# Where each add of a tile's sums waits: on the add itself, not ahead of its address operation

**Trace summary.** One profiled execution on the slowest core, in us unless ns is written; L12 is line 12 of the kernel. 1 busy time (PEld: TensorE's weight loads), 2 busy tenths in 40 slices (PEclk: granted clock), 3 DMA queues, 4 the chain that ended last, 5 costly groups with the idle time before them and its releaser, 6 DMA issues. The chain is left out here.

```text
span 7142.8 us, 170601 instructions
## 1 busy us (share of the span) xinstructions
PE 5323.4 (75%) x50340; PEld 4102.1 (57%) x50340; DVE 4449.4 (62%) x14708; ACT 1931.1 (27%) x6234; POOL 4382.2 (61%) x4479
## 2 busy tenths in 40 slices
PE   5788899888887788888889887556744664576676
PEld 2677777655554565655566655456724563464564
DVE  8888888888985566666666644444344445444444
ACT  2333344444442233344455522100000000100000
POOL 0777777777772577777777775455425552462562
PEclk9555555677776799999988898777867787788788
DMA  3555556666662444444445533457824585674673
GB/s 81 144 151 154 161 170 178 191 197 203 218 221 85 112 109 109 106 121 116 129 143 154 155 89 64 147 201 266 306 93 174 216 322 185 194 247 154 208 257 126
DMA packets 491040, 1188.90 MB, mean 166 GB/s; under 512 B 224849, under 2 KB 259023, under 8 KB 461781
## 3 DMA queue, kind: packets, MB, share of 16 engines
q1 hardware_dynamic: 282778, 678.93, 27.8%
q0 software_dynamic: 167936, 262.17, 16.2%
q10 hardware_dynamic: 40032, 244.07, 8.8%
HBM read 916.33 MB, written 265.18 MB: 165 GB/s over the span
## 5 line engine op out<-in xcount | busy, mean ns | idle before, releaser
L578 POOL DMA_INDIRECT node_arrays<-tab,gather_ids x3920 | 3828.2, 977 | 1689.5 <-issue 1444.7
L1000 PE MATMUL bank<-node_arrays 128*128 128x147 bf16 (+5 forms) x3528 | 710.3, 377 | 255.5 <-ACT node_arrays L952 248.1
L1789 PE MATMUL bank<-node_arrays 128*64 128x72 f32 (+3 forms) x13720 | 698.9, 271 | 192.9 <-DMA node_arrays<-inc 161.0
L1789 PEld LDWEIGHTS bank<-node_arrays 128*64 128x64 f32 x13720 | 675.0, 164 | 202.0 <-DMA node_arrays<-inc 89.7
L1833 DVE TENSOR_TENSOR node_arrays<-node_arrays,bank 128x3 f32 (+5 forms) x2352 | 377.2, 160 | 539.0 <-issue 103.0
L1531 PEld LDWEIGHTS bank<-identity,node_arrays 128*80 128x80 f32 x3136 | 397.3, 164 | 547.8 <-DMA node_arrays<-tab,gather_ids 451.5
L578 POOL DMA_INDIRECT edge_weights<-tab,gather_ids x512 | 484.3, 946 | 368.7 <-issue 281.1
L1013 PE MATMUL bank<-onehot,node_arrays 128*128 128x64 f32 x3136 | 665.9, 382 | 43.1 <-ACT onehot L966 37.2
L1556 DVE TENSOR_SCALAR node_arrays<-node_arrays,window_node_ids 64x512 f32<-64x512 int32 x392 | 202.5, 516 | 781.4 <-PE bank L1531 426.4
L1000 PEld LDWEIGHTS bank<-node_arrays 128*128 128x128 bf16 x3528 | 412.6, 133 | 435.9 <-ACT node_arrays L952 248.0
L1013 PEld LDWEIGHTS bank<-onehot,node_arrays 128*128 128x128 f32 x3136 | 599.1, 285 | 90.4 <-ACT onehot L966 54.4
(11 more groups left out here) (273 smaller groups left out, 7997.9 us busy)
## 6 DMA issues: line engine op xcount, KB each, us to landing
node_arrays<-inc SPq DMA_DIRECT2D x52, 2352.0 KB
node_arrays<-inc SPq DMA_DIRECT2D x60, 1764.0 KB
node_arrays<-in_dst_rows SPq DMA_DIRECT2D x784, 128.0 KB
node_arrays<-tab,gather_ids POOLq DMA_INDIRECT x3936
inc<-node_arrays ACTq DMA_DIRECT2D x36, 1176.0 KB
node_arrays<-inc SPq DMA_DIRECT2D x28, 1400.0 KB
node_arrays<-inc SPq DMA_DIRECT2D x28, 1344.0 KB, 8.6
node_arrays<-inc SPq DMA_DIRECT2D x12, 2940.0 KB
```

Source lines behind the costliest of these rows:

```text
L578: nc.gpsimd.indirect_dma_start(rows[:, u * J + j, :], None, table, bass.IndirectOffsetOnAxis(ap=m.idx[:, u, j:j + 1], axis=0)).then_inc(ga ...
L1000: last = nc.tensor.matmul(build_banks[j][:, 0:g.stretch.width], scaled[g.b][:, j, k, :], mark[:, g.b, j, 0:g.stretch.width], start=(k == 0 ...
L1789: last = nc.tensor.matmul(out, buf.table[:, t, :], inc[:, :, t, :], start=(t < 2), stop=(t >= NT - 2))
```

**Timings so far.**

| | before |
|---|---|
| time, median of 3 (lowest to highest) | 7134.53 us (7113.81 to 7160.23) |
| profiled execution, its time / its span | 7144.57 us / 7142.8 us |
| granted TensorE clock, mean | 0.777 |
| busy: PE / PEld / DVE / ACT / POOL | 75% / 57% / 62% / 27% / 61% |
| adds of layer 2 (L1833) | x2352, 377.2 us busy, 539.0 us idle before them |
| adds of layer 3 (L2308) | x1792, 293.9 us busy, 326.8 us idle before them |
| layer 2's dense sums, first to last add | 4521.9 to 5978.6 us, with the work between its two passes |
| layer 3's, the same | 6139.3 to 7077.2 us |

**Reference program.**

```python
# layer 2, twice (gcn_conv)
norm = dinv[src] * ew * dinv[dst]
msg = norm[:, None] * h[src]
agg = jax.ops.segment_sum(msg, dst, num_segments=num_nodes)
...
# layer 3, twice (_ngcf_conv)
norm = jax.lax.rsqrt(deg_out[src] * deg_in[dst])
h_src = x[src]
h_dst = x[dst]
msg = (h_src @ W1 + h_src * h_dst @ W2) * norm[:, None]
agg = jax.ops.segment_sum(msg, dst, num_segments=n_nodes)
return x @ W1 + agg
```

**Modification.** The wait for the add before (`chain` at least `k`) moves from an instruction of its own ahead of the add's address operation onto the add instruction. Nothing else differs.

```diff
@@ weighted_sums, layer 2 @@
                 for k in range(last + 1):
                     if k and k % 12 == 0:
                         places = window_bases(nc, v, m.tile_i, old.tile(k), 12)
+                    at = ds(places[k % 12], win)
+                    add = nc.vector.tensor_tensor(m.E[:, at], m.E[:, at], m.ps[2 + old.h][:, k * win:(k + 1) * win], ALU.add)
+                    add.then_inc(chain, 1)
                     if k:
-                        v.wait_ge(chain, k)
-                    at = ds(places[k % 12], win)
-                    nc.vector.tensor_tensor(m.E[:, at], m.E[:, at], m.ps[2 + old.h][:, k * win:(k + 1) * win],
-                                            ALU.add).then_inc(chain, 1)
+                        add.wait_op(chain, k, "sem-ge")
@@ stored_sums, layer 3 @@
-                    if k:
-                        v.wait_ge(chain, k)
                     at = ds(places[k % 16], win)
                     add = nc.vector.tensor_tensor(m.E[:, at], m.E[:, at], m.ps[2 + old.h][:, k * win:(k + 1) * win], ALU.add)
+                    if k:
+                        add.wait_op(chain, k, "sem-ge")
                     if k < last:
                         add.then_inc(chain, 1)
```

**Estimate beforehand.** It took VectorE's adds to set the pace in layer 2's narrow steps and layer 3, memory in layer 2's wide steps. Gains of 77 and 102 us made 179, less some 30 gave 150 us, so 6985 us, range 6885 to 7080.

**Effect.** The kernel now needs 4.0% less time.

The changed kernel took 6848.13 us (median of 4 runs, 6831.82 to 6865.53) against 7136.88 us of the kernel before in the same series: ratio 0.9596, 95% interval 0.9556 to 0.9635, so 289 us or 4.0% less.

A forecast was written before the change was run, and what follows sets the result against it.

The forecast's parts named there:

- the size of what the wait held back: Dense sums, layers 2 and 3: 57 ns of address operation per add moves under the add before; pitch near 245 ns.
- the signal itself: Between dense adds of layers 2 and 3: about 84 of the 141 ns is signal and stays after the change.
- The list of stretches that would gain: Layer 2's narrow steps, 1,344 adds, about 77 us; layer 3, 1,792 adds, about 102 us; layer 2's wide steps about nothing.
- The deduction of 30 us for contention: Some 30 us off 179: gathers and incidence share DMA engines; TensorE or address loads hold a few batches; leaves 150 us.
- the widest narrow step: Layer 2's narrow steps: the widest moves more bytes in a shorter batch, one reason for the 30 us deduction.
- best case: Dense adds: all of the 141 ns but a small remainder goes, 100 ns an add on 2,700 adds, gain 270 us.
- The strongest case against a gain: VectorE's queue: address resolved only at dispatch or kept behind the waiting add; 7135 or 7150 us; within 1% 0.12, slower 0.02.

**Why the gain was right in kind and nearly twice the size forecast.**

**The main cause.** A wait that VectorE's queue keeps ahead of an add's address operation holds back three things in a row: 39 ns from the end of the add before to the start of the address operation, 57 ns of address operation, and 47 ns from its end to the start of the add, 143 ns in all. With the wait on the add, the next address operation starts 14 ns after the add before has started and runs under it, and 35 ns lie between two adds. Each add comes 108 ns sooner: the pitch, from the start of one add to the start of the next, fell from 301 to 193 ns in layer 2 and from 305 to 197 ns in layer 3 (width 7). Where VectorE sets the pace, 2,752 adds gave 279 us in the profiled executions (138.8 + 88.1 + 52.2), 101 ns each. The kernel went from 7136.9 to 6848.1 us. With the change in layer 2 alone it took 7000.1 us, so each layer gave about half.

**The step that failed: the size of what the wait held back.** The forecast priced the change at 57 ns for each of 3,136 adds, 179 us before a deduction. It took 141 ns between adds, subtracted the 57 ns that the address operation's record shows, and called the other 84 ns "the signal itself". They were not: only 35 ns stayed. Of what went besides the 57 ns, 47 are the step from the end of the queue's last instruction to the start of the add, and they can be read in the trace of the kernel before, between the end of each FUSED_REGOPS record and the start of the add behind it. They belong to the queue, not to the signal (the last 4 ns are 39 before against 35 after). With a waiting instruction of its own put between address operation and add, so that the address operation was out of the way but the add still had to be taken up after the wait, the pitch was 263 ns and the kernel took 7041.8 us: 45 ns passed from that instruction's end to the add, and only about a third of the gain was there (104 us against 289). With the address operations between the adds of a run left out and the wait on the add, the pitch was the same 193 ns, so the changed kernel hides them wholly.

The Trainium skill describes both kinds (Perfetto Trace Analysis, section "Per-instruction lifecycle"): an instruction of the sequencer alone passes its semaphore wait in the sequencer, before it executes and before anything behind it is fetched, while a VectorE instruction is pushed into a wait queue, passes its wait there, and the sequencer goes on. This case's traces agree: the address operation starts 14 ns into the add before when it carries no wait, and 39 ns after that add's end when it does.

**The list of stretches that would gain: right but for one.** The forecast counted the 1,344 adds of layer 2's widths 3 to 5 and all 1,792 of layer 3 as on the path, and expected about nothing from layer 2's widths 6 to 8. Layer 3's 384 adds of width 10 gained next to nothing, as told below. The 1,008 adds of layer 2's widths 6 to 8 gave -1.2 us (592.3 to 593.5 us), since TensorE waits there for the incidence from memory: width 6 alone became 15.5 us shorter and widths 7 and 8 took that back. The run with layer 2 alone changed took 582.6 us there, so the figure is good to some 10 us. Timeline after, width 8:

```profile
4978.95 1.39 PE L1789 MATMUL bank<-node_arrays 128*64 128x96 f32 x14 [5.53 <-DMA node_arrays<-inc]
```

The waits view of TensorE over the first pass says the same (4820 to 5200 us: wait, total, times, longest; first the kernel after, then the kernel before):

```profile
PE bank L1789 <- DMA node_arrays<-inc: 81.4, 27, 5.5
```

```profile
PE bank L1789 <- DMA node_arrays<-inc: 71.2, 20, 5.3
...
PE bank L1789 <- DVEq L1844: 11.7, 6, 3.5
```

TensorE's wait for the signal of VectorE's queue that a batch is summed (L1844) is gone, and its wait for memory is longer by about as much.

**The deduction of 30 us for contention: wrong in place, and near in share by luck.** It was to come from the DMA engines, in the widest narrow step above all, and from a few batches held by TensorE or by loads of addresses. The narrow steps of layer 2 gave 103 ns for each of their adds (138.8 us / 1,344), out of 108, the widest of them 105 (30.3 us / 288); layer 3's width 9 gave 102 ns, width 7 gave 98. The DMA engines took nothing noticeable back. All 3,136 adds at 108 ns would be 339 us and they gave 286: 53 us less, 16%, where the forecast took off 30 of 179, 17%; but 35 of the 53 are missing in one stretch that it didn't name. That stretch is layer 3's width 10: 384 adds gave 6.9 us. What holds it is GpSimd, which issues the gathers of the late tiles without a break, at 1.25 us each, eight to a batch (timeline after; start, duration, idle before):

```profile
6145.82 0.94 POOL L578 DMA_INDIRECT edge_weights<-tab,gather_ids  x1 [0.30 <-PE bank L2262]
6147.06 0.94 POOL L578 DMA_INDIRECT edge_weights<-tab,gather_ids  x1 [0.30 <-issue]
6148.31 0.95 POOL L578 DMA_INDIRECT edge_weights<-tab,gather_ids  x1 [0.30 <-issue]
...
6154.36 0.71 PE L2262 MATMUL bank<-onehot,edge_weights 128*64 128x64 f32 x5 [1.96 <-DMA edge_weights<-tab,gather_ids]
```

TensorE waits for these gathers. In the first step of width 10 GpSimd issued 71 gathers in 92 us before the change and 73 in 92 us after it, which at 1.25 us each is nearly all of the time in both; a batch has eight of them but only 16 adds. Once those fetched ahead are used up, a batch takes about the 10 us of its eight gathers however fast the adds are. A batch of 32 adds (widths 7 and 9) takes about 11 us after the change, and so does one of 24 adds in layer 2's first step (late adds at 4612.72 and 4623.62 us, 10.9 us apart), so GpSimd's ten are likely the next limit there too; no run tried it.

**The range: too narrow at its low end.** Its best case was 100 ns an add on 2,700 adds, 270 us. The adds and their share on the path came out near that (101 ns on 2,752), and the profiled executions differ by 279 us in all, the medians by 289. But the range began at 6885 us, 20 us above what that best case gives (7135 - 270 = 6865), and even 6865 lay above the measured 6848.1. The centre and the low end rested on the 84 ns being mostly signal, and with 47 of them counted as the queue's, the forecast itself would have been about 104 ns an add (57 + 47).

**The strongest case against a gain**, that the queue works out an address only once the add can be dispatched, so that nothing overlaps, did not happen: in the trace of the changed kernel the record of the address operation lies wholly under the add before it in all 3,791 pairs of adds less than 230 ns apart.

**TensorE's clock is no part of the gain.** The profiled execution of the kernel after shows a mean granted clock of 0.853 against 0.777 before, but another run of the changed kernel took 6831.8 us at 0.789, less than the 6865.5 us at 0.853. With the change in layer 2 alone the mean was 0.857, as high as in the changed kernel, and layer 3 still took 938.2 us from first to last add, against 937.9 in the kernel before and 790.9 in the changed one.

**What to carry to other kernels.**

When an instruction's operand address is worked out at run time and it must wait, look where the wait stands: ahead of the address operation it serializes that operation and the taking up of the instruction behind the signal of the one before, here 143 ns between small adds against 35 with the wait on the instruction itself. Price the move by the records on both sides (end of one, start of the queue's instruction, its end, start of the next), not by the queue instruction's duration alone: here that was 57 of 108 ns. Then multiply only by the instructions in stretches where this engine sets the pace, 2,752 of 4,144 here, and ask of each other stretch which engine or queue holds it.

**What the runs showed of the hardware that was not expected.**

- VectorE's queue costs a step besides the recorded time of each of its instructions: 39 ns from the end of an add to the queue instruction that waited for it, 32 ns from one queue instruction to the next, 45 to 47 ns from the last one to the add. With the wait on the add, 35 ns separate two adds. A waiting instruction recorded at 21 ns thus cost 54 ns an add ahead of the address operation (pitch 355 against 301), and the kernel 2.6%.
- The granted clock of TensorE in the record can differ widely with no difference in the work. In the stretch from 500 to 1000 us, which the change doesn't touch, it reads 0.50 (1.2 GHz) in the kernel before and 1.00 (2.4 GHz) after, and 1.00 in the four experiments too (windows view: stretch, length, busy time of PE, PEld, DVE, ACT and POOL, granted clock, DMA share, GB/s; first line before, second after):

```profile
500.00:1000.00 500.00, 435.22 (x3252) 366.81 (x3253) 437.19 (x1362) 200.10 (x891) 379.88 (x395) 0.50 0.55 159
```

```profile
500.00:1000.00 500.00, 435.46 (x3261) 366.96 (x3261) 437.37 (x1355) 200.54 (x890) 379.66 (x396) 1.00 0.56 160
```

TensorE's busy time is the same to 0.3 us in both. Why the record differs was not tried.
